# Sums, row factors, weight columns and the first masks of a graph attention kernel moved to GpSimd, with the bound in bf16 and tile 0 between its steps

## The edit

GpSimd folds the sums of x into one running 128-column sum, adds the maximum to awh_i and makes `steep`, writes the weight columns of `vals`, and makes both masks of group 0 by multiply and subtract. The maximum of awh_j is taken from the turned rows. The bound's matmuls take bf16 operands. Half of tile 0 is projected ahead of the turned maxima and half behind them. ScalarE forms the row factors by two Relu steps, and makes the steps of groups 0 and 1 in tiles 6 to 21.

```diff
...
+FIRST = 2
...
-        wT, w_abs = (room[:, n * KB * D:(n + 1) * KB * D].rearrange("p (k n) -> p k n", k=KB) for n in range(2))
+        wT = room[:, 0:KB * D].rearrange("p (k n) -> p k n", k=KB)
+        w_abs = room[:, KB * D:KB * D + KB * D // 2].bitcast(BF16).rearrange("p (k n) -> p k n", k=KB)
+        x_bound = room[:, KB * D + KB * D // 2:KB * D + KB * D // 2 + KB * P // 2].bitcast(BF16).rearrange("p (k n) -> p k n", k=KB)
...
+        MASKS_AT = NT - 15
...
+        x_part = s.sb("x_part", [P, KB, CW // 4], F32)
...
+            def part_sum(c):
+
+                half, quarter = CW // 2, CW // 4
+                pool.wait_ge(x_in[c], 16)
+                nc.gpsimd.tensor_tensor(fewer(c), x[c][:, :, 0:half], x[c][:, :, half:CW], ALU.add).then_inc(halved, 1)
+                pool.wait_ge(halved, c + 1)
+                if c == 0:
+                    nc.gpsimd.tensor_tensor(x_part[:], fewer(c)[:, :, 0:quarter], fewer(c)[:, :, quarter:half], ALU.add).then_inc(summed, 1)
+                else:
+                    for n, piece in enumerate((slice(0, quarter), slice(quarter, half))):
+                        pool.wait_ge(summed, 2 * c - 1 + n)
+                        nc.gpsimd.tensor_tensor(x_part[:], x_part[:], fewer(c)[:, :, piece], ALU.add).then_inc(summed, 1)
+
+            def make_row_factors():
+
+                pool.wait_ge(a_copied, C)
+                pool.wait_ge(top_spread, 1)
+                nc.gpsimd.tensor_scalar(k.steep[:], k.a_j[:].rearrange("p t h -> p h t"), STEEP, None, ALU.mult).then_inc(factored, 1)
+                nc.gpsimd.tensor_tensor(t1[:], aij[:, :, 0:H], m_j, ALU.add).then_inc(factored, 1)
+
+            def make_columns():
+
+                for z in range(2):
+                    nc.gpsimd.tensor_copy(vals[:, :, :, z, F], vf[:, z]).then_inc(cols_made, 1)
+                for z in range(2):
+                    pool.wait_ge(cols_made, z + 1)
+                    nc.gpsimd.tensor_tensor(vals[:, :, :, z, 2 * F + 1], vf[:, z], vals[:, :, :, z, F], ALU.subtract).then_inc(cols_made, 1)
+
+            def first_masks(n):
+
+                some = slice(n % 4 * OCT // 4, (n % 4 + 1) * OCT // 4)
+                edges, made = k.strips[0][:, some, :], k.first_step[:, 0, some, :]
+                if n < 4:
+                    if n == 0:
+                        pool.wait_ge(first_stepped, OCT)
+                        pool.wait_ge(first_strip_in, 32)
+                    nc.gpsimd.tensor_tensor(made.bitcast(F8), made, edges, ALU.mult, saturate=False).then_inc(first_pos, 1)
+                else:
+                    pool.wait_ge(first_pos, n - 3)
+                    nc.gpsimd.tensor_tensor(k.first_neg[:, some, :], edges, made.bitcast(F8), ALU.subtract, saturate=False)
 
             for c in range(C):
-
-                pool.wait_ge(x_in[c], 16)
-                if c >= 2:
-                    pool.wait_ge(summed, c - 1)
-                half, quarter = CW // 2, CW // 4
-                nc.gpsimd.tensor_tensor(fewer(c), x[c][:, :, 0:half], x[c][:, :, half:CW], ALU.add).then_inc(halved, 1)
-                pool.wait_ge(halved, 2 * c + 1)
-                nc.gpsimd.tensor_tensor(fewer(c)[:, :, 0:quarter], fewer(c)[:, :, 0:quarter], fewer(c)[:, :, quarter:half],
-                                        ALU.add).then_inc(halved, 1)
+                part_sum(c)
                 if c >= C // 2:
                     lower_x(c - C // 2)
             for t in range(C // 2, NT):
                 lower_x(t)
+                if t == C // 2 + 1:
+                    make_row_factors()
                 if t % 2 == 0 and t // 2 - 2 < C:
                     load_strip(t // 2 - 2)
-            pool.wait_ge(strip_in, 16 * C)
+                if t >= MASKS_AT and (t - MASKS_AT) % 2 == 0:
+                    first_masks((t - MASKS_AT) // 2)
+            make_columns()
...
-            def project(t):
+            def project(t, blocks=range(KB)):
...
-            pe.wait_ge(wide_ready, 1)
+            pe.wait_ge(bound_ready, 1)
             pe.wait_ge(w_made, 1)
             pe.wait_ge(aT_copied, C - 1)
             for kb in range(KB):
-                mm = pe.matmul(ps_aT[:, 0, :], x_wide[:, 0, kb, :], w_abs[:, kb, :], start=kb == 0, stop=kb == KB - 1)
+                mm = pe.matmul(ps_aT[:, 0, :], x_bound[:, kb, :], w_abs[:, kb, :], start=kb == 0, stop=kb == KB - 1)
             mm.then_inc(bound_done, 1)
             turn_a(C - 1)
-
+            project(0, range(2))
+
+            pe.wait_ge(tops_ready, 1)
+            pe.transpose(ps_a[0:H, 0, 0:P], tops[:], k.identf[:]).then_inc(tops_turned, 1)
+            project(0, range(2, KB))
             pe.wait_ge(diag_ready, 1)
-            pe.wait_ge(a_copied, C)
-            pe.matmul(ps_a[:, 0, 0:2 * H], k.ones[0:2 * H, :], top_diag[:], start=True, stop=True).then_inc(spread_done, 1)
-            for t in range(NT):
+            pe.matmul(ps_a[:, 0, P:P + H], k.ones[0:H, :], top_diag[:], start=True, stop=True).then_inc(spread_done, 1)
+            for t in range(1, NT):
...
-            def sum_x(c):
-                dve.wait_ge(halved, 2 * c + 2)
-                nc.vector.tensor_reduce(x_sum[:, :, c], fewer(c)[:, :, 0:CW // 4], X, ALU.add).then_inc(summed, 1)
-
-            def top_of(c):
-                dve.wait_ge(aT_copied, c + 1)
-                nc.vector.tensor_reduce(chunk_topT[:, c:c + 1], aT[:, c, :], X, ALU.max).then_inc(top_done, 1)
...
-                if c > 0:
-                    top_of(c - 1)
-                    sum_x(c - 1)
...
             dve.wait_ge(x_topped, C)
             link(nc.vector.tensor_reduce(x_stat[:, 0, :], x_top[:], X, ALU.max))
-            nc.vector.tensor_copy(x_wide[:, 0], x_stat[:, 0, :].unsqueeze(2).to_broadcast([P, KB, P])).then_inc(wide_ready, 1)
-            top_of(C - 1)
-            dve.wait_ge(top_done, C)
-            link(nc.vector.tensor_reduce(topT[:], chunk_topT[:], X, ALU.max))
-            nc.vector.tensor_scalar(top_diag[:], k.identf[0:2 * H, 0:2 * H], topT[:, 0:1], None, ALU.mult).then_inc(diag_ready, 1)
+            nc.vector.tensor_copy(x_bound, x_stat[:, 0, :].unsqueeze(2).to_broadcast([P, KB, P])).then_inc(bound_ready, 1)
+            dve.wait_ge(a_copied, C)
+            nc.vector.tensor_reduce(tops[:], aij[:, :, H:2 * H].rearrange("p t a -> p a t"), X, ALU.max).then_inc(tops_ready, 1)
+            link(nc.vector.tensor_copy(k.a_j[:], aij[:, :, H:2 * H]))
+            dve.wait_ge(tops_turned, 1)
+            link(nc.vector.tensor_reduce(topT[:], ps_a[0:H, 0, 0:P], X, ALU.max))
+            nc.vector.tensor_scalar(top_diag[:], k.identf[0:H, 0:H], topT[:, 0:1], None, ALU.mult).then_inc(diag_ready, 1)
             dve.wait_ge(bound_done, 1)
             link(nc.vector.tensor_reduce(k.top_wh[:], ps_aT[:, 0, :], X, ALU.max))
+            dve.wait_ge(spread_done, 1)
+            link(nc.vector.tensor_copy(top_a[:], ps_a[:, 0, P:P + H]))
+            dve.sem_inc(top_spread, 1)
+            link(nc.vector.tensor_tensor(shift, k.a_j[:], m_j, ALU.subtract))
+            dve.sem_inc(ready, 1)
             link(nc.vector.tensor_scalar(k.top_wh[:], k.top_wh[:], 1e-30, None, ALU.max))
             link(nc.vector.reciprocal(inv[:], k.top_wh[:]))
-            dve.wait_ge(a_copied, C)
-            link(nc.vector.tensor_copy(k.a_j[:], aij[:, :, H:2 * H]))
-            dve.wait_ge(spread_done, 1)
-            link(nc.vector.tensor_copy(top_a[:], ps_a[:, 0, 0:2 * H]))
-            m_j = top_a[:, H:2 * H].unsqueeze(1).to_broadcast([P, NT, H])
-            link(nc.vector.tensor_tensor(shift, k.a_j[:], m_j, ALU.subtract))
-            dve.sem_inc(ready, 1)
-            sum_x(C - 1)
-            dve.wait_ge(summed, C)
-            link(nc.vector.tensor_reduce(x_stat[:, 1, :], x_sum[:], X, ALU.add))
-            nc.vector.tensor_copy(x_wide[:, 1], x_stat[:, 1, :].unsqueeze(2).to_broadcast([P, KB, P])).then_inc(wide_ready, 1)
             dve.wait_ge(exped, 2)
             link(nc.vector.tensor_scalar(vf[:], vf[:], VSCALE, None, ALU.mult))
             link(nc.vector.tensor_scalar(vg[:], vf[:], inv[:, 0:1], 1.0 / WSCALE, ALU.mult, ALU.mult))
+            dve.sem_inc(ready, 1)
             dve.wait_ge(a_out[0], 16)
             dve.wait_ge(a_out[1], 16 * (C - 1))
+
+            def widen_sum():
+
+                dve.wait_ge(summed, 2 * C - 1)
+                link(nc.vector.tensor_reduce(x_stat[:, 1, :], x_part[:], X, ALU.add))
+                nc.vector.tensor_copy(x_wide, x_stat[:, 1, :].unsqueeze(2).to_broadcast([P, KB, P])).then_inc(wide_ready, 1)
 
...
-                if t == 0:
-                    nc.vector.tensor_scalar(k.steep[:], k.a_j[:].rearrange("p t h -> p h t"), STEEP, None, ALU.mult).then_inc(steep_made, 1)
-                if t == ROWS_AT:
-
-                    link(nc.vector.tensor_tensor(t1[:], aij[:, :, 0:H], m_j, ALU.add))
-                    link(nc.vector.tensor_scalar(t2[:], t1[:], SLOPE, None, ALU.mult))
```

(116 more changed lines are left out.)

4 lines of the change are left out of this document (2 added, 2 removed).

## The program it belongs to

```python
wh = (x @ weight).reshape(n, 8, 64)
awh_i = (wh * linear_i).sum(axis=2)
awh_j = (wh * linear_j).sum(axis=2)
e = leaky_relu(awh_i[:, None, :] + awh_j[None, :, :], negative_slope=0.2)
e = e + ((1.0 - adj) * NEG_INF)[:, :, None]
a = softmax(e, axis=1)
out = einsum('ijh,jhf->ihf', a, wh)
x = layernorm(x + out)
# layer 1: multi-head attention over max(adj, eye), another layer norm
```

## Baseline

| what | before |
|---|---|
| median of three runs | 1748.96 us |
| profiled execution, its own time | 1698.9 us |
| its span on the slowest core (core 7) | 1697.1 us |
| spans of the 8 cores | 1678.1 to 1697.1 us |
| busy PE, DVE, ACT, POOL over the span | 93%, 89%, 79%, 14% |
| last piece of `front` on VectorE | ends at 161.9 us |
| first matmul of `gat` | starts at 165.73 us |
| from 60 to 160 us: PE matmuls of the tiles / VectorE's scaling and low halves | 145.5 us by overlapping records (128 x3, 379 ns each) / 87.2 us |
| 200 to 1000 us: busy DVE | 798.5 of 800 us |

### Its profile

The page is one execution under the profiler, slowest core; times in us unless marked ns, Lnnn a source line. Parts: engine busy times, 40 slices in busy tenths (PEclk is TensorE's granted clock), DMA queues, the critical chain, the costliest instruction groups (busy, mean ns, idle before and its releaser), DMA issues. The chain is left out here.

```text
span 1697.1 us, 48225 instructions; the slowest of 8 cores (1678.1 to 1697.1 us)
## 1 busy us (share of the span) xinstructions
PE 1570.9 (93%) x20802; PEld 1259.4 (74%) x20802; DVE 1505.4 (89%) x2317; ACT 1338.9 (79%) x2030; POOL 230.9 (14%) x218
## 2 busy tenths in 40 slices
PE   7995999999999999999999999978899939999996
PEld 2343999999999999999999998853444415555554
DVE  5799999999999999999999999967877758889854
ACT  2356999999999999999999999833222219999995
POOL 4643001001001000010010000012434020000010
PEclk9997999999999999999999999978999969999999
DMA  8341714516318118136154130148999784433300
GB/s 249 34 31 6 68 30 47 63 30 58 46 31 74 33 31 79 30 37 66 30 53 54 30 80 21 24 84 208 192 213 198 138 182 118 80 90 72 71 2 26
DMA packets 140533, 127.65 MB, mean 75 GB/s; under 512 B 53080, under 2 KB 114144, under 8 KB 137888
## 3 DMA queue, kind: packets, MB, share of 16 engines
q1 hardware_dynamic: 96912, 101.48, 25.0%
q0 software_dynamic: 42240, 23.07, 18.3%
q10 hardware_dynamic: 1168, 0.02, 0.0%
HBM read 156.84 MB, written 28.52 MB: 109 GB/s over the span
## 5 line engine op out<-in xcount | busy, mean ns | idle before, releaser
L748 PE MATMUL g_acc<-l_vals,g_neg 128*128 128x130 f16 x8192 | 946.7, 221 | 0.0
L748 PEld LDWEIGHTS g_acc<-l_vals,g_neg 128*128 128x128 fp8e4 x8192 | 782.1, 95 | 0.0
L585 ACT ACTIVATE g_rest<-l_arow,l_steep 128x512 fp8e5<-128x512 f32 x1152 | 713.8, 708 | 12.9 <-PE g_acc L748 11.0
L748 PE MATMUL g_acc<-l_vals,g_rest 128*128 128x130 f16 x6144 | 715.2, 218 | 5.4 <-DVE g_neg L624 5.4
L748 PEld LDWEIGHTS g_acc<-l_vals,g_rest 128*128 128x128 fp8e4 x6144 | 601.8, 98 | 7.0 <-DVE g_neg L624 7.0
L748 PE MATMUL g_acc<-l_vals,l_first_step 128*128 128x130 f16 x2048 | 244.0, 218 | 19.4 <-DVE g_neg L624 19.1
L585 ACT ACTIVATE l_first_step<-l_arow,l_steep 128x512 fp8e5<-128x512 f32 x363 | 229.2, 709 | 3.1 <-PE g_acc L748 2.8
L748 PEld LDWEIGHTS g_acc<-l_vals,l_first_step 128*128 128x128 fp8e4 x2048 | 201.2, 98 | 20.5 <-DVE g_neg L624 17.1
L604 DVE TENSOR_SCALAR g_rest<-l_arow,l_a_j 128x512 fp8e5<-128x512 f32 x384 | 171.7, 487 | 0.0
L1508 DVE CUSTOM_DVE_ANT_0 m_junk<-m_rough,n_rows 128x1024 bf16<-128x1024 f32 x111 | 135.8, 1223 | 37.5 <-PE m_rough L1356 35.5
L1454 ACT ACTIVATE m_scores<-n_own_strip 128x1024 f32<-128x1024 fp8e4 x128 | 131.7, 1029 | 27.9 <-DMA scr_offset<-m_offset 23.9
(11 more groups left out here) (249 smaller groups left out, 1953.4 us busy)
## 6 DMA issues: line engine op xcount, KB each, us to landing
l_arow<-scr_a_i SPq DMA_DIRECT2D x64, 256.0 KB, 3.4
scr_v<-p_vv SPq DMA_DIRECT2D x8, 1032.0 KB, 10.5
m_v<-scr_v SPq DMA_DIRECT2D x8, 1032.0 KB, 10.8
k_shared<-adjT POOLq DMA_DIRECT2D x32, 256.0 KB, 15.8
l_strip<-adjT POOLq DMA_DIRECT2D x32, 256.0 KB, 23.0
scr_y<-g_num SPq DMA_DIRECT2D x64, 128.0 KB, 3.2
p_nums<-scr_y SPq DMA_DIRECT2D x7, 1024.0 KB, 14.9
p_xs<-x SPq DMA_DIRECT2D x7, 1024.0 KB, 18.5
```

What stands on the lines that cost most here:

```text
L585: ins = nc.scalar.activation(step[n % RING][:, t, :], arow[:, b, :], ACT.Sigmoid, scale=STEEP, bias=k.steep[:, h, OCT * j + t:OCT * j + t ...
L748: mm = pe.matmul(acc[:, b, it, lo:hi], edges[:, t, rows], k.vals[:, OCT * j + t, h, lo:hi], start=j == 0 and t == 0 and lo == 0, stop=j == ...
```

## Expected

VectorE was taken to set the pace up to gat, which is filled on all three engines. Terms of 15.4 us, less perhaps 1 us for GpSimd, gave 14 to 15 us off 1701: 1686 us, range 1676 to 1738.

## On the chip

New time over old: 0.9941, so faster.

Over six runs each the kernel after took 0.9941 of the kernel before, with a 95% interval of 0.9915 to 0.9966: faster by 0.6%, some 10 us. The medians were 1692.26 us (1688.13 to 1714.72) against 1720.09 us (1699.59 to 1752.03). Some executions of either kernel fall in a slower state of a die, which lifts the medians (that of 1748.96 us too); the ratio is formed without them. A later series gave 0.9935 (0.9892 to 0.9978).

The account below looks back on a forecast made before the run.

Parts of the forecast that it names:

- the first tile multiply 5.5 us earlier: Before the tiles: bf16 bound and VectorE's shortened stream, less the turned maxima, bring VectorE's first tile multiply about 5.5 us earlier.
- The 6.41 us of the prediction's sum: Ahead of the first tile multiply: the time of the bound's eight fp32 passes, started after a 3.02 us operand wait.
- less the turned maxima that are new: Before the first tile multiply: an unpriced deduction for the new turned maxima, within the about 5.5 us gain.
- The tile stretch: VectorE's tiles: row factors free 2.3 us, first columns 3.1 us, last columns and steep another 1.2 us.
- The masks: Entry into gat: the first group's masks, ready at its start, take 3.3 us from before the first matmul.
- GpSimd as a brake: Early tiles: GpSimd's extra adds end near 62 us, when tile 3 needs the lowered x, and may cost 1 us.
- The rival: Tiles 17 to 31: 8-bit mask pieces at 9 us stall lowering of x, net 30 us loss, 1718 us; no separate chance.

Follow-up runs that it names:

- the second run of the kernel after: The kernel after, unchanged, profiled once more on another chip; the first matmul of gat came at 151.25 us in the mean of the cores, against 151.30 in its first run.

## Looking back

### Why the prediction was right in its direction and wrong in its size

**The main cause of the measured outcome** is that VectorE sets the pace of the tiles and of the entry into `gat`, and that the change takes work from it there. With the row factors, steep and the weight columns put back on VectorE, the rest left as after, the first matmul of `gat` came at 158.4 us instead of 151.3: 7.1 of the 12.4 us that the change saves up to that mark (163.7 to 151.3, mean of the cores of one trace each; the whole time is too uncertain to tell 7 us). Another 3.3 us are the masks of the first group, made ahead: from VectorE's last low half to that matmul it is 0.57 us, where it was 3.83. This is read from the rows; no run put the masks back alone. By the marks the 12.4 us are 1.15 at the first multiply, 8.0 in the tiles and 3.3 behind them. Behind the mark little changed (`gat` 956.0 and 956.2 us, the rest 567.7 and 568.2), so the 12.4 us fit the ratio of 0.9941, whose interval spans 6 to 14 us.

**The number.** The prediction was 1686 us, counted as 14 to 15 us less than 1701, the lowest time of before. The ratio says 10 us, and the mean of the cores 12 us. The time of 1692.26 us lies in the range of 1676 to 1738, but that range (+52 and -10 us) was widened by the spread of the runs of before and says little. Set beside the median of 1748.96 us that stood for the kernel before, 1686 reads as a gain of 63 us, which no term of the sum bore out. A forecast of a small change should be given as a ratio, or counted from a baseline that is named ahead of the sum.

**The step that failed: the first tile multiply 5.5 us earlier.** It came 1.15 us earlier. What was to bring it forward did so: the last copy of a, which waits for the bound's matmuls, came 5.8 us earlier. The bound started 1.9 us earlier, as VectorE's pass had been relieved (51.4 instead of 53.3 us), and took 3.9 us less (0.98 instead of 4.84, mean of the cores). With the bound alone back in fp32 it took 3.70 us on every core and the copy came 2.4 us later (55.4 instead of 53.0), so that much is the type; most of the rest is that four cores of the kernel before, at a granted clock of 0.66 to 0.83 from 50 to 60 us, took 5.4 to 6.7 us for the same matmuls. The 6.41 us of the prediction's sum were those of one of these cores. But the way from the copy to the multiply grew from 3.9 to 8.5 us, 2.5 of it up to the shift (the subtraction of the maximum) and 2.0 in the two scalings behind it. The sum had no price for either of the two reasons:

- GpSimd's adds had moved under VectorE's instructions. The prediction asked only if GpSimd would be done in time (it said 62 us, and it was 62.4 in the mean), not what else ran until then. VectorE's two scalings, 0.42 and 0.49 us before with GpSimd idle, took 1.57 and 1.37 us, each ending 0.25 to 0.3 us behind a GpSimd instruction; with GpSimd's last sums left out the first was back at 0.43 us, and with the maximum of a taken by rows again as well, the second at 0.49. The Trainium skill, page "SBUF — State Buffer", section "Who interferes with whom", states that GpSimd shares a pair of ports with VectorE's copies and tensor_scalar in their fast modes, and that whichever issues first holds it for its whole instruction. The traces agree: VectorE's instruction ends by GpSimd's end, whatever its own length. The same section states that a reduction on VectorE never contends on this chip, and the one that reduces the bound's product took 0.67 us beside the adds, where it had taken 0.69 with GpSimd idle.
- The turned maxima are a chain behind the last copy. The prediction allowed for them ("less the turned maxima that are new") without a number. Copy to shift took 3.6 us instead of 1.1, and 1.8 us with the maximum taken from the rows of each chunk again and the last adds gone.

With both removed (GpSimd's sums of the last two chunks left out, the maximum of a taken by rows), the multiply came at 57.15 us against 62.69, which is 5.5 us earlier, in a kernel that leaves a part of the sums undone. Against the kernel after, one alone gave 1.5 to 1.8 us (the sums) or 0.6 to 0.9 us (the maxima), as the stream then met the next obstacle. And only 2.9 of the 4.1 us that both gave reached `gat`, as VectorE then had to wait for TensorE, which needs 2.6 us a tile itself (twelve matmuls 0.216 us apart), with the mean's four fp32 matmuls between tiles 4 and 5.

**The tile stretch: right, and a little too small.** The prediction took off 2.3 us of row factors, 3.1 of first columns, and 1.2 of last columns and steep, 6.6 in all; the stretch shrank by 8.0 us. It missed that VectorE's waits for products, 3.8 us on every core before, 3.0 of them behind the mean's matmuls, would go (to nothing on six cores, to 1.4 us on cores 0 and 7), since a later VectorE finds TensorE ahead, and that widening the sum now stands between tiles 1 and 2 with up to 1.75 us.

**The masks: right.** The masks of the first group, made ahead of `gat`, were to save 3.3 us, and 3.3 were measured.

**GpSimd as a brake: partly right.** The prediction allowed 1 us for tile 3, which needs the lowered x behind GpSimd's last adds. TensorE did wait 1.8 us for it on core 2, but VectorE was late enough itself not to feel it there. On cores 0 and 7 TensorE waited 2.7 us, its clock then fell, and VectorE waited 1.42 us at 75.4 us on core 0. By windows (busy us of PE, PEld, which loads TensorE's weights, DVE, ACT and POOL, then the granted clock, the DMA share and GB/s), core 0 of the kernel after:

```profile
60.00:62.00 2.00, 0.00 (x0) 0.00 (x0) 1.75 (x4) 0.70 (x2) 1.92 (x3) 1.00 0.00 0
62.00:64.00 2.00, 1.41 (x4) 0.58 (x5) 1.97 (x4) 1.67 (x4) 2.00 (x3) 0.53 0.00 0
64.00:66.00 2.00, 2.00 (x8) 0.67 (x6) 1.97 (x4) 0.91 (x2) 1.89 (x3) 0.62 0.42 14
```

TensorE stands still from 60 to 62 us, and the clock granted next is 0.53 and 0.62, near its lower level of 1.2 GHz. Core 6 waited as long (2.72 us) and kept 1.00. In the mean of the cores the brake cost VectorE 0.35 us.

**The rival: wrong.** The prediction's way to the other side was that GpSimd's eight mask pieces in 8-bit types take 9 us each and make it 1718 us; they took 2.0 us a piece of 1024 elements, and the lowering of x beside them (1.15 us) stayed in time.

What stays open: how much more than the 12.4 us the change would give if GpSimd's last sums were moved behind the first tiles and kept; no run did that.

### What to carry to other kernels

Work that is moved to GpSimd isn't free because GpSimd was idle: look at which of VectorE's SBUF copies, tensor_scalar and two-input instructions on the path run beside it, and allow up to one GpSimd instruction of wait for each. Where several small obstacles stand in line, taking one away shows its worth only in part, so remove them together before you say what one is worth. And read a change of under 1% from marks in the trace, averaged over the cores, as the stages behind it differ by 20 us from core to core.

### What the runs showed of the hardware

- A VectorE copy or tensor_scalar of fp32 in SBUF beside a GpSimd tensor_tensor took 0.8 to 2.45 us instead of 0.3 to 0.5, and the end of each scaling lay 0.25 to 0.3 us behind GpSimd's end in the rows above, less than its own duration alone. Two tensor_tensor instructions of VectorE with both inputs in SBUF also grew (0.43 to 1.12 and 1.38 us). In the profile all this is busy time of VectorE, not a wait.
- GpSimd multiplied two 8-bit tiles of 1024 elements a partition in 2.0 us, 15% less than it took for an fp32 add of that size (2.34 us).
- TensorE's clock was granted a third value beside its levels of 1.2 and 2.4 GHz (0.5 and 1.00): 0.81. With the sums of two chunks left out, all four cores of the first die had it from 65 to 80 us with TensorE busy without a gap. Here core 0, by windows:

```profile
60.00:66.00 6.00, 6.00 (x29) 2.68 (x27) 5.75 (x10) 3.60 (x7) 3.69 (x4) 0.97 0.62 37
66.00:70.00 4.00, 4.00 (x10) 1.77 (x9) 3.83 (x7) 2.23 (x5) 3.11 (x4) 0.81 0.13 12
70.00:75.00 5.00, 5.00 (x18) 1.96 (x17) 3.44 (x6) 2.52 (x5) 1.88 (x2) 0.81 0.91 58
```

TensorE had been at 1.00 and busy before it fell, so idle time did not bring it down. With the bound back in fp32, two cores of that die had it and two had not. Here core 0 and core 2 of that kernel:

```profile
70.00:90.00 20.00, 20.00 (x89) 8.95 (x88) 19.13 (x30) 16.32 (x31) 10.49 (x11) 1.00 0.64 45
```

```profile
70.00:90.00 20.00, 20.00 (x74) 8.46 (x73) 18.13 (x29) 15.05 (x28) 11.44 (x12) 0.86 0.70 42
```

The Trainium skill, page "TensorE: Matmul & The Clock Gate", section "Seeing it yourself", states that a limit on peak current takes a whole die to 13/16 of the clock (0.8125) once three of its cores run dense matmuls. The value agrees with these rows. The die as the unit agrees with the first of the two kernels and not with the second, where cores 0 and 1 held 1.00 from 50 to 145 us. That load alone does not decide it is shown by the second run of the kernel after and by the one with both obstacles gone, both on another chip: near 1.00 in the same stretch, but for 3.4 us at 0.5 on cores 1 and 7 of the former.
